# A two-block transformer on eight cores: PSUM shared out anew, both heads' maxima in one reduction, identity products on TensorE

## The chip, the cores and the metric

The kernel runs as one program on the 8 cores of one Trainium2 chip. Each core holds 128 of the 1024 query rows and computes everything that these need; the cores exchange nothing, and each repeats the work on the shared keys and values. The time is the device time of the slowest core in microseconds (us). Engine names in the profile: PE is TensorE's matmul, PEld its weight load, DVE is VectorE, ACT is ScalarE, POOL is GpSimd, SP is SyncE, which issues DMAs.

## What is computed

Two blocks, cut to what matters. C is 128, there are 16 heads of 8 dimensions, N is 1024 tokens, the context has 6404 rows:

```
m = silu(cond) @ ada_w + ada_b                  # six shifts, scales and gates
h = layer_norm(x) * (1 + scale) + shift
x = x + mha(h @ qkv_w ...) @ self_o_w * gate    # 1024 keys: "own"
x = x + mha(layer_norm(x) @ q_w, context @ kv_w) @ cross_o_w   # 6404 keys: "cross"
x = x + gelu(layer_norm(x)... @ mlp_w1) @ mlp_w2 * gate        # the MLP
# second block: queries from x, keys and values from the normalised context
x = x + mha(ada_ln(x) @ Wq, ada_ln(context) @ Wkv) @ Wp        # 6404 keys: "last"
```

All of it is float32. Each softmax is taken with the maximum of its row subtracted.

## The kernel before

A core runs three attentions one after the other, `own`, `cross` and `last`, with the projections of the next attention's keys and values worked in beside the current one. Heads are taken in 8 pairs. A head's queries and keys are split into three bf16 parts that are laid in 51 rows of the array: head 0 of a pair in rows 0 to 50, head 1 (called half 1) in rows 64 to 114, so that products of the two halves can run in the array at the same time.

For each pair there are two passes over the keys. The first finds the maximum of each query's scores: TensorE multiplies the queries with a chunk of 512 keys into one bank of PSUM per half (L978), and VectorE reduces the bank to one maximum (L755). This is an *event*. After the last chunk of a pair VectorE cuts the negated maximum into three bf16 parts (L763 to L781), TensorE turns them (the *turn* event, L963), and VectorE copies them into three rows of the pair's queries (L748, L749), so that the second pass gives scores less their maximum. The second pass runs in *batches* of 4 tiles of 128 keys: 8 score products (L994), the exponential on ScalarE (L565), and 4 products with the values (L1010), which sum in `O_BANK`. A pair of `cross` and `last` has 13 chunks (the last one of 260 keys) and 13 batches; one of `own` has 2 and 2.

The maxima of pair p+1 are found beside the batches of pair p. How far ahead is set by numbers: `AHEAD` and `OWN_AHEAD` say how many events the maxima run ahead, and in `cross` and `last` this lead is built up in a ramp, one more event in each of the first batches. `BEHIND` says how many events of the next pair stand before a pair's turn. Pair 0 has no batches beside it; its maxima use two banks at a time. TensorE executes strictly what is written, in the order of `attend`: for batch g an event, the scores of batch g+1, more events, a step of a projection if one is due (`BESIDE`), and then the sums of batch g, which wait for the exponential of batch g.

PSUM has 8 banks of 512 float32 per partition. Before: banks 0 to 3 are two score buffers of two halves each, banks 4 and 5 the maxima, bank 6 the sums, bank 7 (`X_BANK`) everything else. The scores of batch g+1 can so be written while ScalarE reads those of batch g.

Between two attentions there is a chain of small steps: `finish` (L1021), the heads turned (L1076), the output projection (L1078), the token's norm on VectorE and GpSimd, its turn (L935), its queries (L939), and the placing of the queries' parts (L950). After `cross` the MLP (L1114, L1117, L1122) stands in it as well.

## Time and profile before

| | us |
|---|---|
| median of 3 runs | 528.4 (528.15 to 529.23) |
| the profiled execution | 526.2 |
| its span on the slowest core (core 3) | 524.4 |
| PE busy in the span | 439.1 (84%) |
| DVE busy | 389.0 (74%) |
| ACT busy | 304.6 (58%) |
| GpSimd busy | 97.2 (19%) |

The span is the time from the first to the last instruction of core 3; 1.8 us of the profiled execution lie around it. The profiled execution is 2.2 us shorter than the median of the runs. In this span `own` runs from 53.5 to 107 us, `cross` from 119.4 to 328, the MLP and the tokens' steps up to 345.4, and `last` from there to the end. Shares of busy time are averages over stages with different limits, so each stage is read by itself. A product on TensorE is pipelined: its duration in a row is longer than the distance to the next one's start.

### The profile page before, as it was taken

To read this page: it belongs to the slowest core of one execution; us is meant where nothing else is said; L and a number is where in the kernel's file an instruction comes from. 1 tells how busy PE (TensorE), PEld (TensorE's weight loads), DVE (VectorE), ACT (ScalarE), POOL (GpSimd) and SP (SyncE) were. 2 spreads that over 40 slices of the span, in tenths; PEclk is the share of its full clock that TensorE was granted. 3 is DMA by queue.
4 is the path that set the end of the run, shared out by engine and by line. 5 is a ranking of instruction groups with operands and counts; after the bars stand their busy time and mean duration, and the time that the engine had idled before them with its cause. 6 is when DMAs were issued, how large, how long until landed. Compare 5 with 4: busy or idle time off the path is not lost.

```text
span 524.4 us, 11137 instructions; the slowest of 8 cores (518.5 to 524.4 us)
## 1 busy us (share of the span) xinstructions
PE 439.1 (84%) x4526; PEld 205.3 (39%) x4526; DVE 389.0 (74%) x904; ACT 304.6 (58%) x381; POOL 97.2 (19%) x119
## 2 busy tenths in 40 slices
PE   1396599838889999999999988466999999999975
PEld 1374144313333444444444443321234444444432
DVE  4956879546877989899999850358769999999910
ACT  1375167612334767686777778221337677677685
POOL 5702055421300323122222221000000000000000
PEclk9998589866755999999999999655559999999999
DMA  7839425974100618636311003993006525600000
GB/s 232 274 89 161 132 59 130 177 167 104 60 1 20 101 48 145 122 75 121 77 52 42 31 31 65 138 142 49 2 1 95 79 43 71 96 3 1 1 2 6
DMA packets 16443, 42.57 MB, mean 81 GB/s; under 512 B 3668, under 2 KB 9816, under 8 KB 14728
## 3 DMA queue, kind: packets, MB, share of 16 engines
q1 hardware_dynamic: 14984, 36.94, 35.7%
q0 software_dynamic: 1408, 4.92, 3.8%
q8 instruction: 36, 0.59, 0.5%
q14 instruction: 15, 0.12, 0.1%
HBM read 31.16 MB, written 10.69 MB: 80 GB/s over the span
## 4 chain that ended last, share of the span: by engine, by line
PE 56%; DVE 28%; DMA 6%; issue 4%; ACT 4%; SPq 1%; POOL 0%; POOLq 0%; ACTq 0%; DVEq 0%
PE ps L1010 19%; DVE max_part L755 18%; PE ps L978 16%; PE ps L994 9%; PE ps L919 5%; DMA cross_k_parts<-kp 4%; DVE xh L684 4%; PE ps L929 3%; ACT probs L565 2%; DMA x<-in_x_own 2%; PE ps L901 1%; PE ps L1021 1%; DVE max_parts L774 1%; PE ps L950 1%; DVE max_parts L781 1%
## 5 line engine op out<-in xcount | busy, mean ns | idle before, releaser
L755 DVE TENSOR_REDUCE max_part<-ps 128x1 f32<-128x512 f32 (+2 forms) x422 | 280.2, 698 | 45.3 <-PE ps L978 41.8
L565 ACT ACTIVATE probs<-ps 128x1024 f32<-128x1024 f32 (+1 forms) x224 | 224.4, 1009 | 119.2 <-PE ps L994 116.6
L978 PE MATMUL ps<-keys,cross_queries 51*128 51x512 bf16 (+1 forms) x208 | 80.0, 422 | 11.8 <-DVE max_part L755 7.4
L978 PE MATMUL ps<-keys,last_queries 51*128 51x512 bf16 (+1 forms) x208 | 83.0, 438 | 7.5 <-DVE max_part L755 6.6
L1010 PE MATMUL ps<-probs,last_values 128*17 128x256 f32 x816 | 69.4, 408 | 2.2 <-ACT probs L565 1.5
L1010 PE MATMUL ps<-probs,cross_values 128*17 128x256 f32 x816 | 69.6, 408 | 1.6 <-ACT probs L565 1.5
L994 PE MATMUL ps<-last_queries,keys 51*128 51x128 bf16 x816 | 61.4, 228 | 0.5 <-DVE last_queries L749 0.5
L994 PE MATMUL ps<-cross_queries,keys 51*128 51x128 bf16 x816 | 61.2, 228 | 0.0
L978 PEld LDWEIGHTS ps<-keys,cross_queries 51*128 51x128 bf16 x208 | 18.6, 95 | 73.2 <-DVE max_part L755 49.8
L994 PEld LDWEIGHTS ps<-last_queries,keys 51*128 51x128 bf16 x816 | 40.6, 98 | 10.1 <-issue 7.6
L994 PEld LDWEIGHTS ps<-cross_queries,keys 51*128 51x128 bf16 x816 | 40.6, 98 | 10.0 <-issue 7.3
L978 PEld LDWEIGHTS ps<-keys,last_queries 51*128 51x128 bf16 x208 | 18.7, 96 | 64.6 <-DVE max_part L755 57.5
L447 POOL TENSOR_TENSOR rstd<-mv,minus_half 128x4 f32<-128x4 f32 (+2 forms) x19 | 17.4, 917 | 126.9 <-DVE mv L675 126.9
L465 POOL TENSOR_TENSOR kr<-kf,kp 128x512 f32<-128x512 f32 (+1 forms) x19 | 21.0, 1104 | 84.2 <-ACT kp L522 84.2
L789 DVE TENSOR_REDUCE num<-ps 128x16 f32<-128x64 f32 x24 | 4.2, 215 | 42.8 <-PE ps L1021 42.8
L684 DVE TENSOR_SCALAR xh<-nat,mv,rstd 128x128 f32<-128x128 f32 (+1 forms) x59 | 34.3, 776 | 0.1
L514 ACT ACTIVATE kf<-ps,cols 128x512 f32<-128x512 f32 (+1 forms) x28 | 18.9, 674 | 17.8 <-PE ps L919 17.6
L1010 PEld LDWEIGHTS ps<-probs,last_values 128*17 128x17 f32 x816 | 14.0, 97 | 24.5 <-issue 17.1
L1010 PEld LDWEIGHTS ps<-probs,cross_values 128*17 128x17 f32 x816 | 14.2, 97 | 23.8 <-issue 14.6
L522 ACT ACTIVATE kp<-ps,cols 128x512 bf16<-128x512 f32 (+1 forms) x28 | 18.7, 668 | 5.6 <-DMA cross_k_parts<-kp 5.6
L469 POOL TENSOR_TENSOR kp<-kr,kp 128x512 bf16<-128x512 f32 (+1 forms) x19 | 21.0, 1108 | 1.5
L978 PE MATMUL ps<-keys,own_queries 51*128 51x512 bf16 x32 | 13.8, 476 | 8.3 <-issue 6.4
(124 smaller groups left out, 409.4 us busy)
## 6 DMA issues: line engine op xcount, KB each, us to landing
keys<-last_k_parts SPq DMA_DIRECT2D x48, 200.1 KB, 8.6
keys<-cross_k_parts SPq DMA_DIRECT2D x24, 200.1 KB, 6.9
cross_k_parts<-kp POOLq DMA_DIRECT2D x12, 384.0 KB, 7.8
last_k_parts<-kp SPq DMA_DIRECT2D x12, 384.0 KB, 3.7
keys<-cross_k_parts SPq DMA_DIRECT2D x24, 160.0 KB, 10.5
nat<-in_ctx SPq DMA_DIRECT2D x12, 256.0 KB, 3.0
w<-in_w SPq DMA_DIRECT2D x2, 960.0 KB, 14.4
keys<-own_k_parts SPq DMA_DIRECT2D x48, 32.0 KB, 2.8
```

The lines of the kernel that those rows point to most:

```text
L447: nc.gpsimd.tensor_tensor(rstd[:, slot, 0:tiles], mv[:, slot, 0:tiles, 1], minus_half[:, 0:tiles], ALU.pow).then_inc(sem("roots"), 1)
L465: nc.gpsimd.tensor_tensor(kr[:, i, r], kf[:, i, r], parts(0), ALU.subtract).then_inc(sem("pool_split"), 1)
L469: nc.gpsimd.tensor_tensor(parts(2), kr[:, i, r], parts(1), ALU.subtract).then_inc(split_done(c)[0], 1)
L514: nc.scalar.activation(kf[:, c.index % 2, 0:c.rows], ps[:, banks(c)[1], 0:c.rows], ACT.Identity, bias=KEYS[c.at.name][1])
L522: nc.scalar.activation(kp[:, c.index % STORES, SLOT_OF[0], 0:c.rows], ps[:, banks(c)[1], 0:c.rows], ACT.Identity, bias=KEYS[c.at.name][1]) ...
L565: nc.scalar.activation(probs[:, g % 2, :, 0:n, :].rearrange("p s t q -> p s (t q)"), src, ACT.Exp, scale=SCALE).then_inc(sem(f"{at.name}_e ...
L684: return nc.vector.tensor_scalar(target, source, mv[0:r, slot, t, 0:1], rstd[0:r, slot, t:t + 1], ALU.subtract, ALU.mult)
L755: nc.vector.tensor_reduce(max_part[:, p % 2, half, k:k + 1], src.rearrange("p b n -> p (b n)"), AX_X, ALU.max).then_inc(sem(f"{at.name}_ma ...
L919: nc.tensor.matmul(ps[:, banks(c)[1], 0:c.rows], KEYS[c.at.name][0], source(c)[:, 0:c.rows], start=True, stop=True).then_inc(sem("keyed"), 1)
L978: last = nc.tensor.matmul(ps[:, bank + k, 0:width], queries[at.name][rows_of(half), p, :], ring[n % SLOTS][rows_of(half), at.ring_at + c0: ...
L994: last = nc.tensor.matmul(ps[:, S_BANK + 2 * (g % 2) + half, n * P:(n + 1) * P], keys[rows_of(half), at.ring_at + t * P:at.ring_at + (t + ...
L1010: last = nc.tensor.matmul(ps[32 * n:32 * n + VW, O_BANK, 0:2 * P], values[at.name][:, t, p, :], probs[:, g % 2, :, n, :], start=(t < TILES ...
```

## The change

1. PSUM is shared out anew: banks 0 and 1 hold the scores, one bank per half and no second buffer; banks 2 to 5 hold maxima. An event is now one chunk of both halves: two products into two neighbouring banks, and one reduction of 128x2x512 to two maxima. Events take turns between banks 2, 3 and 4, 5. `AHEAD`, `OWN_AHEAD` and `BEHIND` are counted in the new events.
2. The exponential is issued for each half by itself. The scores of half h of batch g+1 wait for the exponential of half h of batch g. Within a batch TensorE's order is: scores of half 0, the event's product of half 1, scores of half 1, the event's product of half 0.
3. `keep_busy(n)` multiplies the 128x128 float32 identity with itself n times into bank 0; nothing reads the result. It stands before `own` (20), after every event of a first pair (3 each), and at the waits between the attentions and in the MLP (3, 1, 8, 1, 5, 1, 1, 1, 9).
4. The four steps that cut a maximum are spread over the first three events of the next pair (`CUTS`), and the banks of the projections that run outside of an attention move.

```diff
-S_BANK, M_BANK, O_BANK, X_BANK = 0, 4, 6, 7
+S_BANK, M_BANK, O_BANK, X_BANK = 0, 2, 6, 7
-OWN_AHEAD, AHEAD = 5, 8
+OWN_AHEAD, AHEAD = 2, 4
-BEHIND = {"own": 3, "cross": 5, "last": 5}
+BEHIND = {"own": 1, "cross": 3, "last": 3}
+CUTS = [[0], [1], [2, 3]]
...
-            def exps(at, g):
-                act.wait_ge(sem(f"{at.name}_scored"), g + 1)
-                if g >= 2:
+            def exps(at, g, half):
+                act.wait_ge(sem(f"{at.name}_scored"), 2 * g + half + 1)
+                if g >= 2 and half == 0:
...
                 for g in range(at.batches):
-                    exps(at, g)
+                    exps(at, g, 0)
                     if g and g % at.per_pair == 0:
                         sums_out(at, g // at.per_pair - 1)
+                    exps(at, g, 1)
...
-                nc.vector.tensor_reduce(max_part[:, p % 2, half, k:k + 1], src.rearrange("p b n -> p (b n)"), AX_X, ALU.max
+                nc.vector.tensor_reduce(max_part[:, p % 2, :, c], ps[:, bank:bank + 2, 0:at.chunk_width(c)], AX_X, ALU.max
...
+            def keep_busy(n):
+
+                for _ in range(n):
+                    nc.tensor.matmul(ps[:, S_BANK, 0:P], ident[:, :], ident[:, :], start=True, stop=True)
...
+            def event(at, e):
+                begin_event(at, e)
+                half_event(at, e, 1)
+                half_event(at, e, 0).then_inc(sem(f"{at.name}_max_scored"), 1)
+                if at.events[e][1] == 0 and e < at.turn_at[0]:
+                    keep_busy(3)
+
+            def scores(at, g, half):
                 p = g // at.per_pair
-                if g % at.per_pair == 0:
+                if g % at.per_pair == 0 and half == 0:
 
                     pe.wait_ge(sem(f"{at.name}_max_free"), at.turn_at[p] + 1)
-                if g >= 2:
-
-                    pe.wait_ge(sem(f"{at.name}_exps"), g - 1)
+                if g:
+
+                    pe.wait_ge(sem(f"{at.name}_exps"), 2 * (g - 1) + half + 1)
...
                     if g + 1 < at.batches:
-                        scores(at, g + 1)
+                        scores(at, g + 1, 0)
+                        if beside:
+                            begin_event(at, done)
+                            half_event(at, done, 1)
+                        scores(at, g + 1, 1)
+                        if beside:
+                            half_event(at, done, 0).then_inc(sem(f"{at.name}_max_scored"), 1)
+                            done += 1
```

TensorE in the middle of `last`, three batches, before (L978 products for maxima, L994 scores, L1010 products with the values):

```order
729 L978 MATMUL ps<-keys,last_queries 128x512
730 L1010 MATMUL ps<-probs,last_values 17x256 x3
731 L978 MATMUL ps<-keys,last_queries 128x512
732 L994 MATMUL ps<-last_queries,keys 128x128 x8
733 L978 MATMUL ps<-keys,last_queries 128x512 x2
734 L1010 MATMUL ps<-probs,last_values 17x256 x4
735 L978 MATMUL ps<-keys,last_queries 128x512
736 L994 MATMUL ps<-last_queries,keys 128x128 x8
737 L978 MATMUL ps<-keys,last_queries 128x512
738 L1010 MATMUL ps<-probs,last_values 17x256 x4
```

The same stretch of the changed kernel (L976 is the product for maxima, L997 scores, L1012 products with the values):

```order
904 L1012 MATMUL ps<-probs,last_values 17x256 x3
905 L997 MATMUL ps<-last_queries,keys 128x128 x4
906 L976 MATMUL ps<-keys,last_queries 128x512
907 L997 MATMUL ps<-last_queries,keys 128x128 x4
908 L976 MATMUL ps<-keys,last_queries 128x512 x3
909 L1012 MATMUL ps<-probs,last_values 17x256 x4
910 L997 MATMUL ps<-last_queries,keys 128x128 x4
911 L976 MATMUL ps<-keys,last_queries 128x512
912 L997 MATMUL ps<-last_queries,keys 128x128 x4
913 L976 MATMUL ps<-keys,last_queries 128x512
914 L1012 MATMUL ps<-probs,last_values 17x256 x4
```

The eight scores of a batch, which stood together, are now two groups of four, each next to a product for maxima of the other half; the number of products is the same.

TensorE in the first pair of `cross`, before (L950 places queries, L901 turns rows of the next keys, L919 and L929 project keys and values):

```order
118 L950 MATMUL ps<-qp,place 128x128 x9
119 L978 MATMUL ps<-keys,cross_queries 128x512 x4
120 L950 MATMUL ps<-qp,place 128x128 x12
121 L901 MATMUL ps<-ident,xh 128x128 x4
122 L978 MATMUL ps<-keys,cross_queries 128x512 x4
123 L919 MATMUL ps<-h_t,w 128x512
124 L978 MATMUL ps<-keys,cross_queries 128x512 x4
125 L929 MATMUL ps<-w,h_t 128x128 x4
126 L978 MATMUL ps<-keys,cross_queries 128x512 x4
```

and in the changed kernel (L890 is the identity product, L947 places queries, L898 turns rows, L916 projects keys):

```order
143 L947 MATMUL ps<-qp,place 128x128 x9
144 L976 MATMUL ps<-keys,cross_queries 128x512 x2
145 L890 MATMUL ps<-ident 128x128 x3
146 L976 MATMUL ps<-keys,cross_queries 128x512 x2
147 L890 MATMUL ps<-ident 128x128 x3
148 L947 MATMUL ps<-qp,place 128x128 x12
149 L898 MATMUL ps<-ident,xh 128x128 x4
150 L976 MATMUL ps<-keys,cross_queries 128x512 x2
151 L890 MATMUL ps<-ident 128x128 x3
152 L976 MATMUL ps<-keys,cross_queries 128x512 x2
153 L890 MATMUL ps<-ident 128x128 x3
154 L916 MATMUL ps<-h_t,w 128x512
```

Three identity products now stand behind each pair of products for maxima, and all other steps of TensorE come behind them in its queue.

TensorE at the start of `own`, changed kernel (L926 projects values; before, the products for maxima followed on it directly):

```order
30 L926 MATMUL ps<-w,last_values 128x128 x4
31 L890 MATMUL ps<-ident 128x128 x20
32 L976 MATMUL ps<-keys,own_queries 128x512 x2
33 L890 MATMUL ps<-ident 128x128 x3
34 L976 MATMUL ps<-keys,own_queries 128x512 x2
35 L890 MATMUL ps<-ident 128x128 x3
```

Twenty identity products moved in ahead of the first product of `own`.

## Rows read from the trace of the kernel before

**Rows 1.** The spans of the cores, with the mean granted clock, slowest core.

```profile
core 3: 524.4 us, clock 0.871
```

**Rows 2.** The page: granted clock in 40 slices, in tenths of full.

```profile
PEclk9998589866755999999999999655559999999999
```

**Rows 3.** Stretches: length, then busy us (instructions) of PE, PEld, DVE, ACT, POOL; granted clock, DMA share, GB/s.

```profile
41.00:50.00 9.00, 6.57 (x32) 4.54 (x30) 5.84 (x10) 5.22 (x9) 2.29 (x3) 0.81 1.03 159
...
53.50:69.00 15.50, 10.99 (x55) 4.53 (x56) 11.77 (x30) 3.20 (x4) 2.37 (x3) 0.50 0.35 99
...
137.70:168.00 30.30, 27.62 (x211) 11.07 (x212) 23.31 (x53) 11.75 (x12) 3.54 (x4) 0.50 0.04 14
...
331.90:345.40 13.50, 6.40 (x23) 4.66 (x23) 3.57 (x14) 2.70 (x8) 1.10 (x2) 0.50 1.00 138
...
364.40:393.00 28.60, 25.89 (x201) 9.55 (x203) 19.12 (x34) 11.15 (x11) 0.00 (x0) 0.50 0.00 1
393.00:501.00 108.00, 105.09 (x1393) 47.37 (x1390) 99.47 (x207) 78.59 (x83) 0.00 (x0) 1.00 0.32 47
```

**Rows 4.** Timeline: start us, duration us, engine, line, operation, [idle before <-releaser]; maxima in ramp of last.

```profile
378.01 2.08 DVE L755 TENSOR_REDUCE max_part<-ps 128x1 f32<-128x512 f32 x3 [0.83 <-PE ps L978]
```

**Rows 5.** Groups of instructions by shape: VectorE's reductions, busy us, mean ns, idle before.

```profile
L755 DVE TENSOR_REDUCE max_part<-ps 128x1 f32<-128x512 f32 x364 | 237.4, 685 | 33.9 <-PE ps L978 30.8
...
L755 DVE TENSOR_REDUCE max_part<-ps 128x1 f32<-128x1024 f32 x26 | 30.4, 1219 | 7.8 <-PE ps L978 7.7
```

**Rows 6.** Timeline: four reductions of 512 and four of 1024 in a row.

```profile
421.65 2.48 DVE L755 TENSOR_REDUCE max_part<-ps 128x1 f32<-128x512 f32 x4 [0.16 <-PE ps L978]
...
346.55 4.71 DVE L755 TENSOR_REDUCE max_part<-ps 128x1 f32<-128x1024 f32 x4 [1.93 <-PE ps L978]
```

**Rows 7.** Groups of instructions by shape: ScalarE's exponentials and a move of 512.

```profile
L565 ACT ACTIVATE probs<-ps 128x1024 f32<-128x1024 f32 x208 | 211.4, 1024 | 115.4 <-PE ps L994 113.2
...
L534 ACT ACTIVATE last_values<-ps 128x512 f32<-128x512 f32 x12 | 7.2, 598 | 5.1 <-PE ps L929 4.7
```

**Rows 8.** Timeline: ScalarE in the last batches of last.

```profile
506.72 6.09 ACT L565 ACTIVATE probs<-ps 128x1024 f32<-128x1024 f32 x6 [0.23 <-PE ps L994]
```

**Rows 9.** Timeline: copy that ends a pair's turn; pairs 0, 1, 7 of cross, of last.

```profile
140.03 0.22 DVE L749 COPY cross_queries<-ps 3x128 bf16<-3x128 bf16 x1
...
169.96 0.22 DVE L749 COPY cross_queries<-ps 3x128 bf16<-3x128 bf16 x1
...
307.35 0.22 DVE L749 COPY cross_queries<-ps 3x128 bf16<-3x128 bf16 x1
...
364.41 0.22 DVE L749 COPY last_queries<-ps 3x128 bf16<-3x128 bf16 x1
...
394.85 0.22 DVE L749 COPY last_queries<-ps 3x128 bf16<-3x128 bf16 x1
...
500.75 0.22 DVE L749 COPY last_queries<-ps 3x128 bf16<-3x128 bf16 x1
```

**Rows 10.** Timeline: four float32 products (x8) at granted clock 0.96, 0.81, 0.50.

```profile
38.28 1.05 PE L929 MATMUL ps<-w,last_values 128*128 128x128 f32 x8
...
42.08 1.24 PE L929 MATMUL ps<-w,last_values 128*128 128x128 f32 x8
...
336.63 2.08 PE L1122 MATMUL ps<-w,hid 128*128 128x128 f32 x8 [0.46 <-ACT hid L639]
```

**Rows 11.** Timeline: TensorE's first product in own.

```profile
53.51 1.04 PE L978 MATMUL ps<-keys,own_queries 51*128 51x512 bf16 x4 [5.94 <-issue]
```

**Rows 12.** Timeline: first product and last maximum of the first pair in cross.

```profile
119.40 1.04 PE L978 MATMUL ps<-keys,cross_queries 51*128 51x512 bf16 x4 [3.45 <-DMA keys<-cross_k_parts]
...
137.28 0.17 DVE L763 TENSOR_REDUCE neg_max<-max_part 128x2 f32<-128x14 f32 x1
```

**Rows 13.** Timeline: TensorE's two longest waits between cross and last.

```profile
333.07 0.47 PE L1114 MATMUL ps<-ident,tok_xh 128*128 128x128 f32 x1 [2.13 <-DVE tok_xh L684]
...
341.23 0.48 PE L935 MATMUL ps<-ident,tok_xh 128*128 128x128 f32 x1 [2.52 <-DVE tok_xh L684]
```

More of the change, by code:

```diff
@@ L741, in event @@
             def event(at, e):
-                what, p, chunks, half = at.events[e]
-                bank, n = at.maximum_bank(e)
+                what, p, c = at.events[e]
+                bank = M_BANK + 2 * (e % 2)
                 dve.wait_ge(sem(f"{at.name}_max_scored"), e + 1)
@@ L1049, in attend @@
                 events(at.first_events())
-                scores(at, 0)
+                for half in range(2):
+                    scores(at, 0, half)
                 finished = 0
                 for g in range(at.batches):
-                    events(min(done + 1, at.events_upto(g)))
+                    beside = done < at.events_upto(g) and g + 1 < at.batches and at.events[done][0] == "chunk" and (
+                        at.turn_at[(g + 1) // at.per_pair] < done)
+                    if not beside:
+                        events(min(done + 1, at.events_upto(g)))
                     if g + 1 < at.batches:
-                        scores(at, g + 1)
+                        scores(at, g + 1, 0)
[6 more added lines that the diff above has]
+                            done += 1
                     events(max(done, at.events_upto(g) - 1))
```

95 lines of the change are left out of this document (49 added, 46 removed).

## The prediction

> **What bounds the kernel now.** I read the spans first [rows 1], then the granted clock over the span [rows 2], then a table by stretches [rows 3], because the clock line says that TensorE ran at its lower level (1.2 GHz, granted 0.50) in three places: the start of `own`, from the first pair's end into the ramp of `cross`, and from the MLP through the ramp of `last`. In the table these are 15.5 + 30.3 + 13.5 + 19 (345.4 to 364.4, the same clock) + 28.6 us, some 107 of 524. In the rest it is at 2.4 GHz, save 9 us at 0.81.
>
> The stretch 393 to 501 of `last` is the clean steady state: DVE 99.5 of 108 us busy, ACT 78.6 [rows 3]. PE shows 105, but its products overlap; the row to trust is VectorE's, which runs four reductions in 2.48 us with 0.16 us of idle time ahead [rows 6]. So VectorE sets the pace there, 0.62 us per event of 512. In the ramp at the lower clock it does not: each batch has three reductions (2.08 us) and 0.83 us of waiting for TensorE, 2.91 us in all [rows 4]. Between the attentions a chain of small steps binds, and in `cross` before its first product a DMA does [rows 12].
>
> **Reductions of both halves.** Four of 512 columns take 2.48 us, 0.62 each; four of 1024 take 4.71, 1.178 each [rows 6]; the group means 685 and 1219 ns [rows 5] include a tail that overlaps. The new form reads the same 1024 columns and writes two numbers instead of one, so I take 1.178. A chunk gets 2 x 0.62 - 1.178 = 0.06 us cheaper, a pair of 12 full chunks 0.74, and its short chunk some 0.2: 1.0 us per pair. VectorE's other work stays.
>
> **Exponentials by halves.** One of 1024 columns takes 1024 ns, a move of 512 columns 598 [rows 7]. The fixed part is paid twice: 2 x 0.598 = 1.196 us per batch against 1.015, which is what six in a row cost each [rows 8]. ScalarE has room for it while VectorE needs 1.36 us per batch; after the last maximum it hasn't. From there 17 batches are left, in `cross` and in `last`, where ScalarE is the pace: 17 x (1.196 - 1.03) = **+2.8 us each**, bounds 2.5 and 4 (the single score buffer may add a wait of TensorE's per batch).
>
> **Steady state of `last`.** Turn to turn, pairs 1 to 7 took (500.75 - 394.85) / 6 = 17.65 us [rows 9]. VectorE's saving alone makes 16.65. The single buffer couples the engines: in a batch TensorE has 0.22 us of scores of half 0 beside the product for maxima of half 1, the same for the other pair, and 0.56 of sums, about 1.0 us; ScalarE 1.2. Both are below VectorE's 1.28, but each now waits for the other twice per batch. I take a quarter of the saving off: 6 x -0.75 = **-4.5 us**, bounds -6 and +2.
>
> **Ramp of `last`.** From pair 0's turn to pair 1's are 394.85 - 364.41 = 30.4 us [rows 9], nearly all at 0.50 [rows 3]. The new ramp has 13 + 3 events there: 16 x 1.178 = 18.8, with 1.2 for cuts and copies and 1 for waits 21. That needs the higher clock, or at least few batches at the lower one; the ramp is 4 batches instead of 8, and in it TensorE's work at the lower clock (two events 1.1, scores 0.4, sums 1.0) about equals VectorE's 2.36, so even then little is lost. **-9.4 us**, bounds -11 and -5.
>
> **First pair of `last`.** An identity product is a float32 product of 128 columns: 1.05 / 4 = 0.26 us at the higher clock, 2.08 / 4 = 0.52 at the lower [rows 10]. An event costs TensorE 0.22 + 3 x 0.26 = 1.0 us against VectorE's 1.178: hidden. **-1 us** for the merged reductions and the faster placing, bounds -2 and +3. At the lower clock an event is 0.43 + 1.56 = 2.0 us and TensorE would bind.
>
> **Between `cross` and `last`.** The products of the MLP and the tokens' steps, some 6 us at 0.50, take half at full: -3 us. What covers the identity products: the 8 (2.1 us) lie in a wait of 2.13, the 9 (2.34) in one of 2.52 [rows 13], the rest in waits of 0.5 to 1.4. The cover is exact only at the higher clock; at the lower one 8 and 9 alone stand out by 2.0 and 2.2 us. **-3 us**, bounds -4 and +3.
>
> **First pair of `cross`.** From the first product to the last maximum it took 137.28 - 119.40 = 17.9 us [rows 12], with VectorE the pace. TensorE now has 13 events of 1.0, placing (1.4 us) and, in its order, two turns of rows and three projections (some 5 us): 19.4 us. It becomes the bound, by 1.5 us. It has also waited 3.45 us for a DMA just before [rows 12], so it may start at the lower clock, where every event takes 1.0 us more. **+4 us**, bounds 0 and +8.
>
> **Ramp and steady state of `cross`.** The ramp, turn to turn, took 29.9 us [rows 9]; the new one 18.8 + 1.2 + 4.7 of norms and statistics beside it = 24.7: **-5 us**, bounds -8 and 0. Turn 1 to turn 7 took 137.4 us for six pairs [rows 9]. VectorE saves 6 x 1.0, but here ScalarE has projections to move out beside its exponentials (2.6 us in each of the chunks, one chunk per 8 batches). With 26 x 0.17 = 4.4 us more per pair it is at about 20 of 22.9 us. **-2 us**, bounds -6 and +9.
>
> **`own`.** The 20 identity products stand where TensorE had waited and then started at once [rows 11]; what it waited for ends just before, so they lie wholly on the path. At the higher clock they take 5.2 us, at the lower 10.4; I take the middle, +7.8. In return the following 15.5 us, of which TensorE was busy 11 at 0.50 [rows 3], run at the higher clock: -4.5. The seven pairs after it save about 0.35 us each from products that run side by side, -2.5. **+1 us**, bounds -3 and +7.
>
> **Sum.** 1 + 4 - 5 - 2 + 2.8 - 3 - 1 - 9.4 - 4.5 + 2.8 = -14.3 us. Against the profiled execution 526.2 - 14.3 = 511.9; the median of the runs lay 2.2 above that execution, so 514.1, called 514.
>
> **A rule against it.** While all cores run float32 products back to back (41 to 50 us), the granted clock is 0.81, and four products take 1.24 us instead of 1.05 [rows 10]. The Trainium skill (TensorE: Matmul & The Clock Gate, "Seeing it yourself") states a peak-current limit to 13/16 of the clock once three cores of a die run dense matmuls. By that rule the identity products, dense and on all cores, would call up what they are to prevent; the trace agrees with its value, 0.81 for 13/16.
>
> **The rivals.**
> (a) *The clock lands at 0.81 where the identity products are dense.* For it: the stretch 41 to 50. Against it: nowhere else in the span, steady state included, does it show. An identity product takes 0.31 us, an event 1.2, more than VectorE's: +0.5 in the first pair of `last`, +3 in that of `cross`, +1.5 between the attentions: 519. Chance 0.12.
> (b) *The clock falls in spite of them*, in the DMA wait and again in the thin ramps. Then the MLP chain gains nothing and pays for its identity products (+6 against the forecast), the ramps lose 3 each: 526. Chance 0.13. For it: at 126.8 to 137.7 it was up and fell, in a first pair where TensorE did work.
> (c) *The single score buffer becomes the bound* (the slower side). Place: batches in which ScalarE also moves out a projection, 4 of 8 in `cross`. If VectorE's long batches (norms) and ScalarE's can't overlap, each batch takes the longer of the two: with 2.2, 2.2, 1.5, 2.0, 1.9, 1.9, 1.9, 1.9 us that is 15.5 us per 8 batches, against 14.5 now, +11 us in `cross` instead of -2, and in `last` +3 instead of -4.5: 514 + 20.5 = 534. It decides against the change once 14 of these 20.5 us come. For it: two handshakes per batch; against it: VectorE keeps two events in hand. Chance 0.15.
> (d) *More is won*: the overlap of halves also shortens `own` and `cross`, and the first pair of `cross` starts at the higher clock: 507. Chance 0.15.
>
> **How the numbers follow.** The forecast, 514 with 509 to 519 around it, gets 0.45. The range 505 to 528 takes in (a), (b) and most of (d) and leaves out (c) and a tail of (d), under 2 in 10. A change under 0.2% (about 1 us) can't be told from none here. Faster: the forecast, (a), (d) and most of (b), 0.81. Same: the upper edge of (b) and a mild (c), 0.05. Slower: (c), 0.14.
>
> **What would show it.** In the new profile: a clock of 1.00 from the first pair of `last` on, and in most of the MLP chain; reductions of both halves at 1.18 us apart; turn to turn 21 us in the ramp of `last` and about 16.9 after it; exponentials of 0.60 us; the last 17 batches at 1.2 us; a first product of `own` at about 61 us; a first pair of `cross` near 22 us. The prediction fails if turn to turn in `last` stays above 17.6 us, if ScalarE's wait for scores and VectorE's wait for events both grow in `cross`, or if the clock is at 0.50 in the ramps.

## The result, and the profile after

The changed kernel takes 543.7 us (median of 4 runs, 543.1 to 545.2), the kernel before, on the same chip, 528.8. The ratio is **1.028, 95% interval 1.024 to 1.033**: slower, outside the forecast range. Every kernel here, the one before included, has some executions that are some per cent longer with the cores of one die at a lower granted clock; the medians and ratios below are of the others. First the span of the slowest core and the granted clock in 40 slices (for [rows 1, 2]):

```profile
core 5: 541.3 us, clock 0.936
...
PEclk9999776986989798999999999999799999999999
```

The mean clock rose from 0.871 to 0.936, and the kernel got slower: a higher mean clock did not make up for what was lost elsewhere. The stretches of core 5 (for [rows 3]; length, busy us of PE, PEld, DVE, ACT, POOL, clock, DMA share, GB/s):

```profile
41.00:50.00 9.00, 5.30 (x30) 3.67 (x28) 5.12 (x8) 4.57 (x9) 2.29 (x3) 1.00 1.04 150
64.00:113.40 49.40, 37.42 (x306) 18.57 (x306) 29.34 (x86) 24.10 (x47) 18.47 (x20) 0.79 0.48 86
345.00:382.00 37.00, 31.80 (x253) 23.72 (x251) 21.44 (x42) 9.59 (x20) 1.10 (x2) 1.00 0.88 123
404.40:513.80 109.40, 94.98 (x1358) 44.55 (x1358) 92.61 (x127) 83.09 (x156) 0.00 (x0) 1.00 0.32 47
```

In the last row, the steady state of `last`, VectorE is busy 92.6 of 109.4 us, 85%, where it was 99.5 of 108, 92%. It lost work, and the stretch did not get shorter. The first row is the stretch of real float32 products that ran at 0.81 before [rows 3]; here it ran at 1.00. The copies that end a turn (for [rows 9]) give the stages, the first products of `own`, `cross` and `last` their starts (for [rows 11, 12]), and the shapes the new durations (for [rows 5, 7]):

```profile
157.45 0.22 DVE L744 COPY cross_queries<-ps 3x128 bf16<-3x128 bf16 x1
182.14 0.22 DVE L744 COPY cross_queries<-ps 3x128 bf16<-3x128 bf16 x1
323.40 0.22 DVE L744 COPY cross_queries<-ps 3x128 bf16<-3x128 bf16 x1
381.91 0.22 DVE L744 COPY last_queries<-ps 3x128 bf16<-3x128 bf16 x1
404.40 0.22 DVE L744 COPY last_queries<-ps 3x128 bf16<-3x128 bf16 x1
513.77 0.22 DVE L744 COPY last_queries<-ps 3x128 bf16<-3x128 bf16 x1
```

```profile
53.66 7.03 PE L890 MATMUL ps<-ident 128*128 128x128 f32 x40 [7.20 <-ACT cross_values L528]
60.62 0.39 PE L976 MATMUL ps<-keys,own_queries 51*128 51x512 bf16 x2
...
134.60 0.39 PE L976 MATMUL ps<-keys,cross_queries 51*128 51x512 bf16 x2 [0.29 <-ACT cross_queries L548]
...
363.76 0.39 PE L976 MATMUL ps<-keys,last_queries 51*128 51x512 bf16 x2 [0.18 <-ACT last_queries L548]
```

```profile
L748 DVE TENSOR_REDUCE max_part<-ps 128x2 f32<-128x1024 f32 x208 | 248.6, 1220 | 67.8 <-PE ps L976 67.0
L558 ACT ACTIVATE probs<-ps 128x512 f32<-128x512 f32 x416 | 229.8, 597 | 73.5 <-PE ps L997 70.5
```

By stages, core 5 after against core 3 before, the slowest of each; the sum of the differences is, up to rounding, that of the spans, 541.3 - 524.4 = 16.9 us:

| stage | before | after | measured | forecast |
|---|---|---|---|---|
| start to `cross`'s first product (`own` in it) | 119.4 | 134.6 | +15.2 | +1 |
| to `cross`'s first turn | 20.6 | 22.9 | +2.2 | +4 |
| ramp of `cross` | 29.9 | 24.7 | -5.2 | -5 |
| steady state of `cross` | 137.4 | 141.3 | +3.9 | -2 |
| to `last`'s first product (tail, MLP, tokens) | 38.1 | 40.4 | +2.3 | +2.8 - 3 |
| to `last`'s first turn | 19.0 | 18.2 | -0.8 | -1 |
| ramp of `last` | 30.4 | 22.5 | -7.9 | -9.4 |
| steady state of `last` | 105.9 | 109.4 | +3.5 | -4.5 |
| tail of `last` | 23.7 | 27.5 | +3.8 | +2.8 |

Two rows depend on the core that is read. The first product of `cross` comes at 113.2 to 119.4 us on the eight cores before and at 125.5 to 134.6 after. The steady state of `cross` takes 137.4 us on all cores before; after, it takes 137.5 on cores 0 and 2, whose clock is 0.99 in it, and 140.8 to 142.9 on the others, at 0.93 to 0.95. The 3.9 us of core 5 stand beside 13.7 us at 0.50 inside that stretch; why the clock fell there is open. The tail of `last` is 27.5 us on six cores, and 29.2 and 31.1 on cores 1 and 6, where its clock is 0.85 and 0.77.

The chain of waits in the steady state of `last` shows what took VectorE's place (start us, us, what):

```profile
430.82 0.23 PE ps L997
431.05 0.06 PE ps L976
431.10 0.11 PE ps L997 x2
431.21 0.56 PE ps L1012 x8
431.78 0.16 PE ps L997
431.94 0.06 PE ps L976
431.99 0.13 PE ps L997 x2
432.12 0.02 issue
432.14 1.09 ACT probs L558 x2
433.24 0.05 issue
433.28 0.23 PE ps L997
...
439.95 1.14 DVE max_part L748
...
441.20 0.17 DVE max_parts L773
...
441.51 0.22 PE ps L973 x2
```

Two things are to be seen. From 430.82 to 433.28 runs a closed loop without VectorE: scores, sums, scores, two exponentials, scores again, 2.46 us, and it comes back at 435.74. In those 2.46 us ScalarE issues four exponentials, so it is the time of two batches. And at 441.51 TensorE has waited for the cut of the maximum before it can turn it (L973). The list of waits has both, in us, times, longest:

```profile
PEld ps L997 <- ACT probs L558: 104.1, 239, 1.8
PE ps L973 <- DVE max_parts L773: 23.2, 18, 2.5
```

Before, TensorE's longest wait in that list was for VectorE's reductions, 112.7 us.

### The profile page after: what moved, and what is told of

Same layout as the page of the kernel before. It is cut to its first block, busy times and chain, and to the rows that moved or that the text cites. A ratio compares the mean times of both kernels' runs of the same rounds, so it can differ in the third digit from the quotient of the medians.

```text
span 541.3 us, 11775 instructions; the slowest of 8 cores (532.4 to 541.3 us)
## 1 busy us (share of the span) xinstructions
PE 446.1 (82%) x4832; PEld 242.9 (45%) x4832; DVE 367.6 (68%) x706; ACT 324.8 (60%) x605; POOL 97.2 (18%) x119
## 4 chain that ended last, share of the span: by engine, by line
PE 49%; DVE 26%; ACT 14%; issue 6%; DMA 4%; SPq 0%; POOLq 0%; POOL 0%; ACTq 0%
DVE max_part L748 17%; PE ps L997 14%; PE ps L1012 12%; ACT probs L558 12%; PE ps L976 6%; PE ps L916 5%; PE ps L890 5%; PE ps L926 4%; DVE xh L679 3%; DMA cross_k_parts<-kp 2%; DMA x<-in_x_own 2%; ACT kp L516 1%; PE ps L898 1%; PE ps L1023 1%; PE ps L947 1%
## 5 line engine op out<-in xcount | busy, mean ns | idle before, releaser
L748 DVE TENSOR_REDUCE max_part<-ps 128x2 f32<-128x1024 f32 (+1 forms) x224 | 259.6, 1183 | 69.2 <-PE ps L976 67.7
L558 ACT ACTIVATE probs<-ps 128x512 f32<-128x512 f32 (+1 forms) x448 | 243.8, 589 | 92.4 <-PE ps L997 89.3
L997 PE MATMUL ps<-cross_queries,keys 51*128 51x128 bf16 x816 | 71.9, 224 | 8.4 <-ACT probs L558 4.8
L997 PE MATMUL ps<-last_queries,keys 51*128 51x128 bf16 x816 | 71.8, 220 | 8.2 <-ACT probs L558 5.1
L997 PEld LDWEIGHTS ps<-cross_queries,keys 51*128 51x128 bf16 x816 | 45.0, 97 | 62.0 <-ACT probs L558 43.2
L997 PEld LDWEIGHTS ps<-last_queries,keys 51*128 51x128 bf16 x816 | 44.9, 95 | 59.9 <-ACT probs L558 49.6
L1012 PE MATMUL ps<-probs,cross_values 128*17 128x256 f32 x816 | 67.4, 396 | 0.2 <-ACT probs L558 0.2
L1012 PE MATMUL ps<-probs,last_values 128*17 128x256 f32 x816 | 65.9, 390 | 0.2 <-ACT probs L558 0.2
L976 PE MATMUL ps<-keys,cross_queries 51*128 51x512 bf16 (+1 forms) x208 | 63.9, 398 | 2.7 <-DVE max_part L748 2.2
L976 PE MATMUL ps<-keys,last_queries 51*128 51x512 bf16 (+1 forms) x208 | 63.1, 388 | 3.6 <-DVE max_part L748 3.5
L890 PE MATMUL ps<-ident 128*128 128x128 f32 x306 | 48.5, 304 | 7.2 <-ACT cross_values L528 7.2
L890 PEld LDWEIGHTS ps<-ident 128*128 128x128 f32 x306 | 42.0, 211 | 13.5 <-issue 13.2
L508 ACT ACTIVATE kf<-ps,cols 128x512 f32<-128x512 f32 (+1 forms) x28 | 18.8, 673 | 24.8 <-PE ps L916 24.7
L973 PE MATMUL ps<-ident,max_parts 128*3 128x128 bf16 x48 | 5.5, 223 | 23.2 <-DVE max_parts L773 23.2
L997 PE MATMUL ps<-own_queries,keys 51*128 51x128 bf16 x128 | 14.0, 251 | 11.5 <-ACT probs L558 10.9
L1012 PEld LDWEIGHTS ps<-probs,cross_values 128*17 128x17 f32 x816 | 14.0, 96 | 20.9 <-ACT probs L558 9.5
L976 PEld LDWEIGHTS ps<-keys,cross_queries 51*128 51x128 bf16 x208 | 17.5, 94 | 9.5 <-DVE max_part L748 7.4
```

Of the source, the lines that this page charges most:

```text
L508: nc.scalar.activation(kf[:, c.index % 2, 0:c.rows], ps[:, banks(c)[1], 0:c.rows], ACT.Identity, bias=KEYS[c.at.name][1])
L558: nc.scalar.activation(probs[:, g % 2, half, 0:n, :].rearrange("p t q -> p (t q)"), ps[:, S_BANK + half, 0:n * P], ACT.Exp, scale=SCALE).t ...
L748: nc.vector.tensor_reduce(max_part[:, p % 2, :, c], ps[:, bank:bank + 2, 0:at.chunk_width(c)], AX_X, ALU.max).then_inc(sem(f"{at.name}_max ...
L890: nc.tensor.matmul(ps[:, S_BANK, 0:P], ident[:, :], ident[:, :], start=True, stop=True)
L976: return nc.tensor.matmul(ps[:, bank + half, 0:width], queries[at.name][rows_of(half), p, :], ring[(PAIRS * at.index + p) % SLOTS][rows_of ...
L997: last = nc.tensor.matmul(ps[:, S_BANK + half, n * P:(n + 1) * P], keys[rows_of(half), at.ring_at + t * P:at.ring_at + (t + 1) * P], queri ...
```

## The experiments

Ratios are to the kernel before, run on the same chip; the chips differ from run to run, so small differences are to be read from the ratios. Stage times of a run are of one representative core; "tail" is from the last turn to the end.

**The split without the identity products.**

```diff
-                for _ in range(n):
+                for _ in range(0):
```

> The changed kernel with every identity product taken out; the new share of PSUM, both heads' maxima in one reduction and the halved exponentials stay. Theory T1 (the single score buffer, with an exponential per half, is what made the kernel slower; the identity products alone give something back): slower than the changed kernel's 543.7, about 550 to 556, since the 7 us of the twenty products ahead of own go, but the clock is at its lower level in the first pairs, the ramps and the MLP again. Rival T2 (the identity products cost more than they bring, above all the twenty ahead of own): faster than 543.7, at 530 to 538.

536.3 us, 1.013 (1.006 to 1.021). The split alone is slower than before. Its ramps are already short, 25.0 and 22.7 us, its steady state and tail of `last` long, 111.1 (109.4 on the six cores where the clock stays at 1.00) and 28.4, and `own`'s seven turns take 46.0 (before 41.1 on core 3, 39.3 on others). From the seventh turn of `cross` to `last`'s first product it takes 42.9 us; with the identity products 40.4. On core 5, 13.6 of the 23.5 us of `last`'s ramp are at 0.50, and the ramp is only 1.0 us longer than in the change.

**The identity products without the split**, at the same places of the kernel before.

> The kernel before, with the identity products of the change at the same places (three after each double event of a first pair, into a bank that nothing reads); PSUM and exponentials as before. T1: the clock is up in the ramp of last and the MLP chain, which gives 3 + 8 us and some 5 in cross, less 7 ahead of own: 517 to 524. T2: own starts 7 us later and cross too, at least 529 and up to 536. Ramp of last, turn to turn, 22 to 23 us instead of 30.4 by both.

547.7 us (two runs, 544.2 and 551.2), 1.034 (1.021 to 1.047). The ramps stay at 29.0 and 30.0. In the first pair of `last` and the MLP chain the clock is 0.95 to 1.00, but in the ramps it is back at 0.51 to 0.59: identity products in a first pair do not hold it through the old ramp. So this run does not say what a higher clock would have made of the old ramp; e1 says that the new order of events makes it short with hardly any help of the clock. The first pair of `cross` goes wrong, as the timeline of TensorE shows:

```profile
119.46 1.01 PE L983 MATMUL ps<-keys,cross_queries 51*128 51x512 bf16 x2 [6.14 <-DMA keys<-cross_k_parts]
120.40 1.65 PE L898 MATMUL ps<-ident 128*128 128x128 f32 x6
121.98 1.03 PE L983 MATMUL ps<-keys,cross_queries 51*128 51x512 bf16 x2
```

TensorE came out of a wait of 6.14 us for a DMA at the lower clock; three identity products then take 1.65 us, an event 2.5, and own's last turn to the first of `cross` 53.4 us instead of 40.3.

**The change without the twenty ahead of `own`.**

> The changed kernel without the twenty identity products ahead of own, all others kept. If they lie wholly on the path: 7 us faster than 543.7, 536 to 537. If own pays back by a lower clock, or the DMA ahead of cross binds (it did before, by 3.45 us): 538 to 543. If they bring what they cost, within 1 us of 543.7.

537.9 us, 1.016 (1.008 to 1.025), some 6 us less than the change. On core 4 `own`'s first turn comes at 57.3 instead of 65.1 (core 5 of the change), and its seven turns still take 48.5; on the eight cores they take 44.2 to 48.5, with the twenty 44.1 to 48.6. The twenty are paid for and bring nothing back that these stages show.

**The exponentials by halves alone**, on the kernel before.

```diff
-                nc.scalar.activation(probs[:, g % 2, :, 0:n, :].rearrange("p s t q -> p s (t q)"), src, ACT.Exp,
-                                     scale=SCALE).then_inc(sem(f"{at.name}_exps"), 1)
+                for half in range(2):
+                    last = nc.scalar.activation(probs[:, g % 2, half, 0:n, :].rearrange("p t q -> p (t q)"), src[:, half, :],
+                                                ACT.Exp, scale=SCALE)
+                last.then_inc(sem(f"{at.name}_exps"), 1)
```

> The kernel before, only each exponential issued as two of 512 columns, both score buffers kept and TensorE still waiting for a whole batch. It prices ScalarE's second fixed part without the single buffer. If that fixed part is what binds in the changed kernel: 538 or more. If it costs only where ScalarE is the pace, the last 17 batches of cross and last: 17 x 0.16 x 2 = 5 us, 533 to 535, and turn to turn in last stays at 17.6 us.

531.0 us, 1.002 (0.998 to 1.006): no difference that can be told. In the tail, with two score buffers:

```profile
509.62 10.61 ACT L566 ACTIVATE probs<-ps 128x512 f32<-128x512 f32 x20 [0.16 <-PE ps L996]
```

10.61 / 20 = 0.53 us per half, 1.06 per batch against 1.015 [rows 8]. I had taken the duration of a row (0.598) for the distance of two starts.

**The turns one event later**, on the change.

```diff
-OWN_AHEAD, AHEAD = 2, 4
+OWN_AHEAD, AHEAD = 2, 5
...
-BEHIND = {"own": 1, "cross": 3, "last": 3}
+BEHIND = {"own": 1, "cross": 4, "last": 4}
```

> The changed kernel with one more event of the next pair ahead of each turn in cross and last (BEHIND 3 to 4, AHEAD 4 to 5), nothing else. In the changed kernel the last two cuts follow directly on the third event's reduction and TensorE's turn waits for them, 1.2 to 1.5 us per pair. T1a (that wait is on the path, beside a loop of 1.23 us per batch): turn to turn in last 17.2 us instead of 18.2, in cross 0.5 to 1 less, 531 to 537 in all. Rival T1b (the loop through the single score buffer binds alone, and the turn's wait only uses time that is lost anyway): 18.0 us and more, within 2 us of 543.7.

530.9 us, 1.003 (0.999 to 1.008), some 13 us less than the change. Turns 1 to 7 of `last` take 102.5, those of `cross` 132.5 (130.6 on four cores). TensorE's wait for the cut (L773) falls from 23.2 us in 18 waits to 8.3 in 6. In the change the turn stood right behind the event that makes the last two cuts; now one event lies between (and the maxima run one event further ahead).

The 102.5 flatters this version. The edit moves turns 1 to 6 one event later and not turn 7, which has no next pair; so the last of the six intervals gets short and the tail long. The five intervals before it, from turn 1 to turn 6 of `last`, in the kernel before (core 3), the change (core 5) and this version (core 6), with this version's last turn:

```profile
394.85:484.40 89.55, 88.41 (x1169) 39.77 (x1169) 83.45 (x171) 66.34 (x71) 0.00 (x0) 1.00 0.39 57
```

```profile
404.40:498.11 93.71, 81.84 (x1174) 38.36 (x1176) 79.69 (x107) 71.95 (x135) 0.00 (x0) 1.00 0.37 54
```

```profile
396.48:485.08 88.60, 82.54 (x1172) 39.04 (x1168) 78.51 (x106) 71.93 (x136) 0.00 (x0) 1.00 0.39 58
...
498.96 0.22 DVE L744 COPY last_queries<-ps 3x128 bf16<-3x128 bf16 x1
```

The later turn takes 93.7 - 88.6 = 5.1 us off five pairs. Against the kernel before, VectorE's work fell by 83.5 - 78.5 = 4.9 us, as forecast, but the stretch by only 1.0. The last interval is 498.96 - 485.08 = 13.9 us (before 16.4), and the tail 28.8 (before 23.7). In `cross`, on the four cores where the clock stays at 1.00, the same five intervals take 112.8 us instead of 116.9.

**Half of the value products left out** (2 of 4 per batch, so that the sums are not those wanted), and, as a harder version, **all value products of five batches of a pair replaced by one of a single column**.

> The changed kernel with only two of the four products with the values in each batch; the other half of each sum is left out, so the output is not the reference's. T1b (exponential of half 1, scores of half 1, sums, next scores of half 0, two exponentials, a loop of 2.46 us per two batches with the 0.56 us of sums in it): the last 17 batches 0.14 us shorter each (27.5 to 25 us) and turn to turn in last 1 to 1.8 us less. If VectorE or the turn's wait binds, turn to turn stays within 0.3 us of 18.2. If ScalarE binds, both stay.

> The changed kernel, but in cross and last the products with the values of batches 1, 3, 5, 7 and 9 of each pair are left out (one product of one column stands in their place), so the output is not the reference's. e6 left the time of the sums as it was, since the four products of a batch run side by side; here the 0.56 us go whole. T1b (the sums lie in the loop through the single score buffer): the last batches get shorter, 27.5 to about 25.5 us after the last turn of last, and turn to turn of pairs 1 to 7 of last falls from 109.4 us by 2 to 6. If ScalarE or VectorE alone binds, both stay within 0.5 us on cores whose clock stays up.

551.9 us, 1.043 (1.037 to 1.049), and 584.8 in a single run of the second. In the first, the tail of `last` takes 35.7 us at a clock of 0.51 on five cores and 29.1 at 0.85 on the other three. Neither tests the loop as I meant it. Two products take as long as four:

```profile
438.28 0.61 PE L1012 MATMUL ps<-probs,last_values 128*17 128x256 f32 x4
```

(in the chain, 0.54 for these four records against 0.56 for the eight above): the four value products of a batch run side by side. On core 3, at clock 1.00, `last`'s turns 1 to 7 take 109.0 us, as in the change. In the second version the clock fell within the steady state, on core 5 to 0.69 from 480 to 524 us.

**Identity products between `cross` and `last` alone**, on the kernel before.

> The kernel before with identity products only between cross and last (3, 1, 8, 1, 1, 9, 1, 5, 1), none in first pairs and none ahead of own. If the clock holds there: the chain from the last sum of cross to the first maximum of last is 2.5 to 3 us shorter (16.5 instead of 19), 525 to 526 against 528.8, that is a ratio of 0.994 to 0.996. Rival: the first maximum of last waits for the keys' DMA or for something else, ratio 0.999 to 1.001. The ramp of last stays near 30 us by both, as e2 showed.

525.2 us, 0.992 (0.989 to 0.995). That is the part of them which pays: from the seventh turn of `cross` to the first of `last` 52.8 to 54.4 us instead of 57.1.

**The parts that paid together**: the change with the later turns, and identity products between `cross` and `last` alone.

> The changed kernel's share of PSUM and events, with BEHIND 4 and AHEAD 5, and identity products only between cross and last. From e1 (ratio 1.013) less 2.5 us between the attentions and what e5 gives: by T1a 8 to 12 us, so 518 to 526, below the kernel before; by T1b 531 to 535.

524.9 us, 0.990 (0.987 to 0.994), no different from the identity products between `cross` and `last` alone (0.992): what the rest wins in the ramps and in `cross`, it loses in `own` and in the tails. `own` still takes 47.4.

**More maxima ahead in `own`**, on the change and on the version before this.

```diff
-OWN_AHEAD, AHEAD = 2, 4
+OWN_AHEAD, AHEAD = 3, 4
...
-BEHIND = {"own": 1, "cross": 3, "last": 3}
+BEHIND = {"own": 2, "cross": 3, "last": 3}
```

> The changed kernel with BEHIND 2 instead of 1 and OWN_AHEAD 3 instead of 2 for own only. If own's loss is the turn's wait for the cuts, as in cross and last: own 40 to 43 us from its first to its last turn instead of 44 to 48.6, 540 in all. If own is bound by ScalarE's and TensorE's waits for each other around the keys' and values' projections (single score buffer): 44 us or more, within 2 us of 543.7.

> e8 with the change of e10. If e10's change brings 3 to 5 us in own: ratio 0.980 to 0.986, the best version so far. If not: 0.988 to 0.993 as e8.

546.9 us, 1.034 (1.029 to 1.039), and 528.2, 1.001 (0.998 to 1.004). `own` takes 46.8 and 47.2 us, and the way to `cross`'s first turn gets longer. So the order of its events was not what held `own` up.

**Identity products in the first pairs alone**, on the change.

> The changed kernel with the identity products of the first pairs alone (three after each event); none ahead of own, none between the attentions. Against e1 (none at all, ratio 1.013): if they cost where TensorE becomes the bound, cross's first pair takes 2 to 5 us longer and last's 0 to 2 longer, ramps at most 1 us shorter, so a ratio of 1.018 to 1.025. If the higher clock pays for them: 1.005 to 1.013.

546.2 us, 1.032 (1.027 to 1.037). `cross`'s first pair takes 25.0 to 25.8 us, where it took 19.0 to 20.3 with none (e1). Its ramp is 23.0, but from its seventh turn to the first of `last` it takes 62.8 to 64.1 us, where it took 60.0 with no identity products (e1) and 58.5 with all: without those in the MLP chain, the ones in `last`'s first pair cost 3 to 4 us.

**Two score buffers in `own` again**, on the change: batches alternate between banks 0, 1 and 4, 5, and all events of `own` use banks 2 and 3.

```diff
-                                     ps[:, S_BANK + half, 0:n * P], ACT.Exp, scale=SCALE
+                                     ps[:, S_BANK + half + (4 * (g % 2) if at is OWN else 0), 0:n * P], ACT.Exp, scale=SCALE
...
-                if g:
+                ago = 2 if at is OWN else 1
+                bank = S_BANK + half + (4 * (g % 2) if at is OWN else 0)
+                if g >= ago:
...
-                    pe.wait_ge(sem(f"{at.name}_exps"), 2 * (g - 1) + half + 1)
+                    pe.wait_ge(sem(f"{at.name}_exps"), 2 * (g - ago) + half + 1)
```

> The changed kernel with the score banks of the first attention (own) doubled again: its batches alternate between banks 0, 1 and 4, 5, its events all use banks 2 and 3. Cross and last are as in the change. Theory (the loss inside own is the loop between TensorE and ScalarE over a single pair of score banks): the seven later turns of own take 39 to 41 us instead of 44 to 48.6, the stages behind keep their durations, and the median falls by about 5 us, to about 539. Rival 1 (the loss is the new order of the events among the batches, with too few of them done ahead): own stays at 45 us or more, and with one pair of event banks it even gets 1 to 3 us longer; the median is 543 to 547. Rival 2 (own is short but the next stage waits for its data instead): own falls and the way to cross's first product grows by the same amount; the median is 543.

542.3 us, 1.024 (1.019 to 1.029). `own`'s seven turns take 40.4 to 41.9 us on all cores (44 to 48.6 in the change): the single score buffer was what made `own` long. With it, `own` is also longer where the clock is lower, from 44.1 us at 0.96 (core 1) to 48.6 at 0.77 (core 7) in the change; without it, 40.4 to 41.9 at 0.85 to 0.92. The way from there to `cross`'s first product shrinks too, from 20.1 to 21.5 us in the change to 17.2 to 20.0 here. The median fell by less than the 5 us; in the profiled execution the tail got longer on six cores at a fallen clock, most on core 2, 35.1 us at 0.57. Cores 3 and 7, whose tails were not disturbed (27.5 us), have spans of 530.8 and 528.6. Why the clock fell there is open.

**The same in all three attentions**, so that one pair of banks holds all events.

> The same in all three attentions: scores alternate between banks 0, 1 and 4, 5, all events use banks 2 and 3, so that each event waits for VectorE to be done with the one before. Theory (a single pair of score banks makes the loop of 2.46 us per two batches): the stretch of the last seven turns of last loses its loop; the tail behind the last turn falls from 27.5 to about 24, own from about 46 to about 40. In the steady state the wait moves to the events: with 5 events per pair, each a reduction of 1.18 us and a refill of the banks, VectorE's loop is short of binding, and last's turns 1 to 7 take 103 to 107 us instead of 109.4. Rival (single event banks bind): turns 1 to 7 take 115 us or more and the ramp of the first turn 28 to 32 us instead of 22.5, the tail still falls to 24.

671.5 us, 1.270 (1.266 to 1.274). Both theories are off by far: VectorE and TensorE now work in turns, as the timeline of VectorE shows:

```profile
502.04 1.23 DVE L748 TENSOR_REDUCE max_part<-ps 128x2 f32<-128x1024 f32 x1 [0.74 <-PE ps L977]
504.00 1.23 DVE L748 TENSOR_REDUCE max_part<-ps 128x2 f32<-128x1024 f32 x1 [0.74 <-PE ps L977]
```

An event comes every 1.96 us, not every 1.2, and TensorE's clock, 0.56 to 0.57 over `last`'s turns 1 to 7, may add to it. `last`'s turns 1 to 7 take 182 us, the ramps 36.7 and 36.3. In `cross` and `last` the two event buffers are needed.

**Two score buffers in `own`, on the parts that paid together.**

> The version with turns one event later and identity products between cross and last alone (which took 525.2), with own's score banks doubled as well. Theory (own's loss is the single pair of score banks): own falls from 47 to about 40 us, the median to about 519. Rival (order of events): own stays at 46 to 49 and the median at 524 to 527.

517.1 us, **0.979 (0.975 to 0.982)**, near the theory's 519; `own` takes 40.8 to 41.9 us. ScalarE's timeline in `own` shows one pair's period, in the change (core 5) and here (core 4):

```profile
75.24 0.60 ACT L528 ACTIVATE cross_values<-ps 128x512 f32<-128x512 f32 x1 [2.75 <-PE ps L926]
...
82.46 0.60 ACT L528 ACTIVATE cross_values<-ps 128x512 f32<-128x512 f32 x1 [1.58 <-PE ps L926]
```

```profile
68.44 0.60 ACT L528 ACTIVATE cross_values<-ps 128x512 f32<-128x512 f32 x1 [1.02 <-PE ps L926]
...
73.93 0.60 ACT L528 ACTIVATE cross_values<-ps 128x512 f32<-128x512 f32 x1 [1.07 <-PE ps L926]
```

82.46 - 75.24 = 7.2 us against 73.93 - 68.44 = 5.5. With one buffer the next scores wait for exponentials that stand on ScalarE behind the moves of a projection, and that projection TensorE makes only after its last scores. The chain of the change on core 5 has all of it in a row:

```profile
68.21 2.02 PE ps L916 x2
70.28 0.56 issue
70.84 0.68 ACT kp L516
71.52 0.50 ACT probs L558
...
72.15 0.26 PE ps L997
```

From 70.23 to 72.15 TensorE stands still, once per pair.

**And two score buffers in the last pair of `cross` and of `last`**, where no maxima are left and banks 4 and 5 are free.

```diff
-                ago = 2 if at is OWN else 1
+                ago = 2 if at is OWN or g >= 7 * at.per_pair else 1
```

> The version before this one (turns one event later, identity products between cross and last alone, own's score banks doubled; 517.3 us), and the scores of the last pair of cross and of last alternate between banks 0, 1 and 4, 5 too, since all maxima have been read by then. Theory (after the last turn the loop over a single pair of score banks, 2.46 us per two batches, makes the tail longer than it was): from last's seventh turn to the end it takes 24 to 26 us on cores where the clock stays up (28.8 now), from cross's seventh turn to last's first one 55 to 56.5 us (59 now), together 6 us, and the median is about 511.5. Rival (the tail is long since each exponential is issued twice): both stay within 1 us of what they are, median 517.

510.8 us, **0.966 (0.961 to 0.971)**, 3.4% faster than before. `last`'s tail is 26.9 instead of 28.8 (half of what I expected), `cross`'s seventh turn to `last`'s first 56.2 instead of 59.1. These are 4.8 us of the 6.3 between the medians, so that the nearness to the theory's 511.5 is in part luck: the tails of e15 were up to 32.4 us long, at a clock of 0.78 to 0.90, on four cores, and here only core 3's is longer than the rest, 28.2 at 0.86. ScalarE's exponentials behind the last turn: in a row here (core 1), then in number, with their least, median and greatest duration in ns and their first and last start in us, before (core 3) and in the change (core 5):

```profile
488.49 11.72 ACT L558 ACTIVATE probs<-ps 128x512 f32<-128x512 f32 x22
```

```profile
L565 ACT ACTIVATE probs<-ps x16: 811/1022/1030, 501.3 to 517.0; 128x1024 f32<-128x1024 f32 x14, 128x768 f32<-128x768 f32 x2
```

```profile
L558 ACT ACTIVATE probs<-ps x34: 485/592/604, 513.9 to 534.2; 128x512 f32<-128x512 f32 x30, 128x384 f32<-128x384 f32 x4
```

With two buffers a half costs 0.53 us and ScalarE does not wait. With one, a half costs 20.3 / 33 = 0.62, a batch 1.23, against 15.7 / 15 = 1.05 before. And the change has 17 batches behind its last turn where the kernel before has 16; with the turns one event later it is 18.

## Why the prediction was wrong

It put 0.45 on 514 and named the single score buffer, rival (c), as the way to slower, 534, with 0.15. The time lies beyond (c). Term by term:

- **`own`, +1 forecast, +15.2 measured.** This is nearly half of the miss. The twenty cost what was said: TensorE's first product at 60.62 instead of 53.51, +7.1 against +7.8. The payback of 4.5 + 2.5 did not come: this is the step of the prediction that failed most. The seven turns took 7.2 us longer on these cores, and longer than before, 44.1 to 48.6 against 39.3 to 41.1, on all eight. I had looked for the coupling of TensorE and ScalarE in `cross` and `last`, and not in `own`, where every pair has a projection beside its two batches. e13 and e15 show the cause, the single score buffer: with two in `own`, the turns take 40.4 to 41.9. The wait of 3.45 us for a DMA ahead of `cross` [rows 12] was slack, and it is gone (134.60 waits 0.29 for a queries' copy); the way from the last turn to that product is still 1.6 us longer, and no run gives each part's share of it.
- **First pair of `cross`, +4 forecast, +2.2 measured.** Right, and for the reason given: TensorE, at a clock of 0.99 to 1.00, is the bound there, with 1.18 us per event beside the placing; without identity products (e1) the pair takes 19.0 to 20.3 us instead of 22.9. The lower clock that I feared is what e2 ran into.
- **Ramps, -5 and -9.4 forecast, -5.2 and -7.9 measured.** Right in size, and by the second of the two conditions that the prediction named, few batches at the lower clock. The ramp is not all at 1.00: the clock is 0.85 over it, and the sign "1.00 from the first pair of `last` on" did not come. It did not matter, as e1's ramp shows, 23.5 us with 13.6 of them at 0.50.
- **Steady state, -2 and -4.5 forecast, +3.9 and +3.5 measured.** The failed step is "both are below VectorE's 1.28, but each now waits for the other". I had added the work within each engine (1.0 and 1.2 us) and took the larger; the waits make a loop of both, by the rows of the chain 0.23 + 0.17 + 0.56 + 0.35 + 0.02 + 1.09 + 0.05, the 2.46 us for two batches. Taken alone that is 1.23 us per batch, still under 1.28. What put it over is the turn: after the loop TensorE also waited for the cuts (L773, 23 us in 18 waits), and for this wait the prediction has no term. With the turn one event later (e5) that is 5.1 us less in five pairs. But even then `last` has little of its saving. VectorE's work fell by 4.9 us in five pairs, as forecast, and the stretch by 1.0, so that not a quarter of the saving was lost but four fifths; what holds the rest is not shown, as no run has two score buffers and two event buffers there. In `cross` 4.1 us came in five pairs, at a clock of 1.00; of its +3.9, which is core 5's, cores 0 and 2 have 0.1, at a clock of 0.99. `BEHIND` was the number to check: it is counted in new events, and the last cuts had moved from the second chunk of a pair to the third, so that no event was left between them and the turn.
- **Tails, +2.8 each forecast; `last` +3.8 measured, `cross` +4.8 (42.9 in e1 against 38.1).** The sign was right, the reason wrong: halving the exponentials costs 0.6 us in the tail (e4). In `last`, 17 batches of 1.23 us stand behind the last turn, before 16 of 1.05: one more batch, 1.2 us, and 16 x 0.18 = 2.9, together near the 3.8. The prediction took 17 for both. Two score buffers in the last pair (e16, 18 batches) give back 1.9 us in `last` and 2.9 in `cross`.
- **Between `cross` and `last`, -3 forecast, -2.5 measured** (40.4 against 42.9 in e1; in e7, 35.6 on most cores against 38.1 before). Right.
- **First pair of `last`, -1 forecast, -0.8 measured.** Right; the price of its identity products is in it, about 1 us (18.2 against 17.2 in e1).

Rival (a) did not come: in the first pair of `last` and in the MLP chain, with identity products on all cores, the clock is 1.00 (the row 345 to 382 above). But the real float32 products, on which it was built, ran at 1.00 this time too (the row 41 to 50). Rival (b), the clock falls in spite of them, came in part: 0.79 from 64 to 113 us on core 5 (0.77 to 0.96 over `own` on the eight cores, 0.80 to 0.84 before), and 6.8 us at 0.50 in the ramp of `last`; in the MLP chain it did not.

What stays open: why the clock falls in the steady state of `cross` and in the tail of `last` on some cores and not on others, in the change (0.77 in the tail of core 6) as in e13; what keeps `last` from four fifths of VectorE's saving in e5; and how much of the loss of e9 is the clock's and how much that of its altered waits.

## What to carry to other kernels

When a buffer goes from two to one, write out the loop of waits that it closes, over both engines and with everything that stands between in program order, in every stage, and above all in the one with most work beside it: busy time per engine says nothing of it. When the unit of a distance such as `BEHIND` changes, check what the distance covered, here a chain of cuts. Identity products paid here only where TensorE waits anyway, between `cross` and `last` (e7); ahead of `own`, twenty cost 7 us of TensorE and some 6 of the whole (e3), and in `cross`'s first pair, where they make TensorE the bound, 5 us or more by themselves (e11). And when two versions are compared from mark to mark, count the work behind the mark: a last turn that comes earlier makes the steady state short and the tail long, and nothing is won.

## What was unexpected of the hardware

- Four value products of a batch, 17 columns of weights each and written to different partitions of the bank, take 0.56 us, two take 0.54: they run side by side, and leaving two out saves next to nothing.
- A kernel with less work on TensorE was slower: with the value products of five batches in thirteen gone from `cross` and `last` (e9, a single run), 584.8 us instead of 543.7, at a clock of 0.77 to 0.82 over the span instead of 0.94 to 0.96. Its steady state of `last` ran at 0.59 to 0.75, the change's at 1.00 (404 to 514 us). Its waits differ as well, so that the clock's share is not shown.
- The granted clock of 0.81 between 41 and 50 us [rows 3, 10] stands in the profile of the kernel before, on all eight cores, and in no profile of the other kernels, though all have the same float32 products there; in the change they ran at 1.00 on core 5. So these profiles can't say whether identity products would call it up. The Trainium skill (TensorE: Matmul & The Clock Gate, "Seeing it yourself") says that the limit depends on the data and that all-zero or all-ones operands do not trip it; no run here changed the data. The prediction had cited the rule without this condition.
- The distance of two exponentials of 512 columns is 0.53 us where their rows show 0.60, and of two of 1024 columns 1.01 where they show 1.02. Splitting one in two costs 0.05 us.
